# Another choice of the scan blocks whose product is taken from transposed rows

**Profile.** How to read it: one execution, slowest core, us unless ns; L and a number is a source line. 1 busy time by engine, 2 the same in 40 slices (tenths; PEclk the granted TensorE clock), 3 DMA queues, 4 the chain that set the end, 5 groups by cost and what they waited for, 6 DMA issues and landing times.

```text
span 26836.8 us, 389689 instructions
## 1 busy us (share of the span) xinstructions
PE 24470.2 (91%) x96900; PEld 13624.4 (51%) x96900; DVE 24453.3 (91%) x17369; ACT 22597.6 (84%) x52325; POOL 20734.0 (77%) x12084
## 2 busy tenths in 40 slices
PE   8999999999999999999989999999999999999999
PEld 4555554555555554555445555455555455554555
DVE  8898998899898998899889999999999999999999
ACT  8788988788788988789878898888988888988888
POOL 8677977788677977778767887777977777977778
PEclk9999999999999999999999999999999999999999
DMA  4443544344443544444434444444544444544444
GB/s 153 126 129 129 168 127 127 129 142 155 126 129 129 161 134 127 129 138 158 127 124 140 152 157 138 140 137 139 164 145 138 139 141 140 169 138 138 138 141 149
DMA packets 1414971, 3764.08 MB, mean 140 GB/s; under 512 B 205408, under 2 KB 205536, under 8 KB 1412064
## 3 DMA queue, kind: packets, MB, share of 16 engines
q1 hardware_dynamic: 1412448, 3736.17, 43.8%
HBM read 3659.85 MB, written 47.19 MB: 138 GB/s over the span
## 4 chain that ended last, share of the span: by engine, by line
PE 31%; issue 24%; DVE 23%; ACT 18%; POOL 3%; DVEq 0%; ACTq 0%; DMA 0%; POOLq 0%; SPq 0%
PE ps L801 12%; DVE ps L1423 8%; DVE arena L1428 8%; ACT arena L1202 8%; ACT arena L1136 4%; PE ps L769 4%; DVE arena L564 3%; PE ps L621 2%; POOL arena L1551 2%; PE ps L789 2%; PE ps L680 1%; PE ps L806 1%; PE ps L807 1%; PE ps L645 1%; PE ps L658 1%
## 5 line engine op out<-in xcount | busy, mean ns | idle before, releaser
L1551 POOL TENSOR_TENSOR arena<-arena 128x768 f32<-128x768 f32 x9216 | 16584.8, 1826 | 1422.9 <-DVE arena L1428 1310.3
L801 PE MATMUL ps<-arena,consts 128*128 128x384 f32 x36864 | 13633.9, 493 | 220.4 <-ACT arena L1236 179.6
L1428 DVE TENSOR_TENSOR_SCAN arena<-arena,carry,ps 128x768 f32<-128x768 f32 x6144 | 10910.0, 1805 | 415.3 <-PE ps L769 259.8
L1136 ACT ACTIVATE arena<-arena,An 128x768 f32<-128x768 f32 x9216 | 8446.4, 930 | 516.3 <-POOL arena L1551 505.5
L801 PEld LDWEIGHTS ps<-arena,consts 128*128 128x128 f32 x36864 | 6315.5, 191 | 3932.9 <-issue 430.8
L1428 DVE TENSOR_TENSOR_SCAN arena<-arena,ps 128x768 f32<-128x768 f32 x3072 | 5287.0, 1746 | 395.6 <-PE ps L769 296.7
L1423 DVE TENSOR_TENSOR ps<-ps,arena 128x768 f32<-128x768 f32 x5216 | 4920.6, 943 | 298.5 <-PE ps L789 293.8
L1202 ACT ACTIVATE arena<-arena 128x64 f32<-128x64 f32 (+1 forms) x14976 | 4266.6, 367 | 456.1 <-PE ps L769 429.8
L769 PE MATMUL ps<-consts,arena 128*128 128x128 f32 x24000 | 3386.8, 278 | 988.8 <-DVE arena L1428 755.9
L1202 ACT ACTIVATE arena<-arena,bT 128x64 f32<-128x64 f32 (+1 forms) x14592 | 4169.6, 368 | 95.5 <-PE ps L769 73.8
L769 PEld LDWEIGHTS ps<-consts,arena 128*128 128x128 f32 x24000 | 2751.8, 142 | 2819.4 <-issue 1644.1
(11 more groups left out here) (182 smaller groups left out, 19449.4 us busy)
## 6 DMA issues: line engine op xcount, KB each, us to landing
arena<-c_rows SPq DMA_DIRECT2D x6144, 384.0 KB, 3.8
arena<-c_rows SPq DMA_DIRECT2D x6144, 192.0 KB, 3.5
arena<-arena SPq DMA_DIRECT2D x384, 72.0 KB, 2.6
c_rows<-arena SPq DMA_DIRECT2D x96, 192.0 KB, 3.1
arena<-x SPq DMA_DIRECT2D x17, 864.0 KB, 4.4
arena<-mid SPq DMA_DIRECT2D x17, 864.0 KB, 4.5
mid<-arena SPq DMA_DIRECT2D x16, 864.0 KB, 4.2
out<-arena SPq DMA_DIRECT2D x16, 864.0 KB, 4.6
```

The source lines that it names most:

```text
L801: mm = pe.matmul(y_part[:, h, :], ident, hC[it % NH][:, h * SEG:(h + 1) * SEG], start=(n == 0), stop=(n == NS - 1))
L1136: act.activation(state_at[it % NW], delta[g % 2], ACT.Exp, scale=An[:, slot(s) * NS + n:slot(s) * NS + n + 1]).then_inc(sem["da_ready"], 1)
L1428: dve.tensor_tensor_scan(a[:, ::back], a[:, ::back], slots[it % 2][:, ::back], 0.0 if k == 0 else carry[:, n:n + 1], ALU.mult, ALU.add).th ...
L1551: pool.tensor_tensor(hC[it % NH], state_at[it % NW], Csb[b], ALU.mult).then_inc(sem["hc_ready"], 1)
```

**Starting point.**

- median of 3 runs: 26847.7 us (26844.5 to 26856.27)
- the profiled execution's own time: 26838.63 us
- span of its profile: 26836.8 us
- granted TensorE clock, mean: 0.971
- TensorE busy: 24470.2 us (91%)
- VectorE busy: 24453.3 us (91%)
- ScalarE busy: 22597.6 us (84%)
- GpSimd busy: 20734.0 us (77%)

**Computes.**

```python
# 192 inner channels, 16 states, 4 directions, L = 48*48 = 2304 positions
xc = silu(depthwise_conv(x @ in_proj, conv_w))
xs = cross_scan(xc)                        # rows, columns, and both reversed
dts, Bm, Cm = split(x_proj @ xs)
delta = softplus(dt_proj @ dts + dt_bias)
def step(h, inp):
    d_t, u_t, B_t, C_t = inp
    h = h * exp(d_t[..., None] * A) + (d_t * u_t)[..., None] * B_t[:, :, None, :]
    return (h, einsum('bkdn,bkn->bkd', h, C_t))
y = merge_of_directions(scan(step) + Ds * xs) * silu(z)
# then the output projection (layer 0 adds a convolution branch, layer 1 a norm),
# a residual, and a feed-forward network in rounded 8-bit values
```

**Change tried.** One line changes: which of a group's 16 blocks are turned. Mixed groups (j = 1) have 3, 4, 9, 13, 15 in place of 4, 6, 10, 13, 14. Plain groups (j = 0 and 2) have 2, 4, 6, 9, 10, 14, 15, without 13. The first group of an image keeps its own list, TURNED_FIRST.

```diff
-TURNED = {0: (2, 4, 6, 9, 10, 13, 14, 15), 1: (4, 6, 10, 13, 14), 2: (2, 4, 6, 9, 10, 13, 14, 15)}
+TURNED = {0: (2, 4, 6, 9, 10, 14, 15), 1: (3, 4, 9, 13, 15), 2: (2, 4, 6, 9, 10, 14, 15)}
 TURNED_FIRST = (6, 10, 13, 14)
```

**After the run.** Run time stayed within half a per cent, down by 0.34%.

| | before | after |
|---|---|---|
| median | 26845.42 us (26836.99 to 26856.27, 7 runs) | 26752.96 us (26747.98 to 26760.23, 7 runs) |
| ratio | | 0.9966, 95% interval 0.9954 to 0.9977 |
| span of the profile | 26836.8 us | 26749.0 us |
| VectorE busy | 24453.3 us | 24745.7 us |
| VectorE not busy (span less busy) | 2383.5 us | 2003.3 us |

The kernel became 92 us faster, where 75 us slower was forecast; the time lies inside the stated range, on its other side. VectorE is busy 292 us more and stands idle 380 us less.

The account below looks back on a forecast made before the run. GpSimd was taken as the scan stage's floor, with VectorE close to it in plain groups. Plain groups +3.5 and mixed groups -1 gave 2.5 us an image, about 80 us over 32: 26,920 us, range 26,680 to 27,130.

Parts of the forecast that it names:

- What a product costs: VectorE, 12 newly ordinary blocks an image: one added product of 943 ns each, 11.3 us an image, 362 us over 32.
- the first step that failed: Plain groups: a ninth product shrinks VectorE's idle 1.5 us to 0.5; 0.5 us on seven or so groups, 3.5 an image.
- GpSimd as the floor: Scan stage between convolution and tail: GpSimd, unchanged, is the floor, twenty operations of 1.82 us (36.4) a plain group.
- Relief of ScalarE: Plain groups: ScalarE loses some 1.85 us a block, 22 us an image; where it and TensorE lead, relief pays the product.
- The strongest way to the other side: VectorE's idle before scans comes from ScalarE running late; 4 to 5 us an image won, about 26,700 us; faster: 0.36.
- the second step that failed: Six mixed groups: count stays five, VectorE 97% busy, little to win; block 6's scaling leaves ScalarE's fifth step; -1 us an image.
- Block 15 turned: Mixed groups: block 15 now delays the next transposition; counted within the mixed groups' -1 us an image.

**Why the prediction was wrong.**

The main cause: the change made the kernel 92 us faster (26845.42 to 26752.96 us) because the new list of the mixed groups takes turned blocks away from the places where TensorE has extra work. With that list alone the kernel was 79 us faster; with block 13 of the plain groups made ordinary and nothing else it was 2 us slower, within its interval (0.9991 to 1.0011). The groups of an image are numbered 0 to 17 here, and their times are from the end of the last scan before to the end of their own last scan, summed over the 32 passes (16 images, two layers).

- **What a product costs.** Forecast: 0.943 us for each of 384 blocks. In the chain of scans a turned block takes 1.70 us and an ordinary one 2.71, so 1.01 us. Near enough. A scan of 768 columns takes 1.75 us and a product of the same size 0.943, so the scan takes 1.86 times as long. That agrees with the Trainium skill, "DVE: opcode table, instruction layouts, handler registers and perf-mode slots", section 6, by which the built-in scan runs at half throughput.
- **The plain groups, the first step that failed.** Forecast: 3.5 us an image more, by 0.5 us on each of seven or so groups, since a ninth product leaves VectorE almost without idle time and a queue in order doesn't run that full; in the other groups the relief would pay for the product. In the traces the twelve groups lost nothing: 14356.2 us before and 14351.4 after. VectorE's queue does run that full: in the kernel after it was busy 44.46 us of 45 in a stretch of plain groups (550 to 595 us). The loss came in some groups: 7, 8, 12 and 14 took 72 us more, 2.3 us an image. What was put at nothing was the gain: group 15 took 40 us less, 16 and 17 together 21, and 6 15. The idle time was taken as an average of 1.5 us a group; in fact it sat in a few blocks. In groups 10 and 11 the turned blocks 14 and 15 came at TensorE's pace of 1.95 us each and not at VectorE's 1.70; in 15 to 17 block 15 stood behind a long sum of TensorE's and took 4.53 us, and 3.53 to 3.83 after; and in group 11 and others the first broadcast came 0.6 us late behind the run of turned blocks. The product of block 13 went into such waits: 326 us more at block 13, 333 less at blocks 14, 15 and 0. That it came out even is a balance of groups and not a rule. That place decides and not the load was shown by leaving out block 4 in place of 13: 351 us slower. There the products' 388 us were nearly all paid.
- **GpSimd as the floor.** Forecast: its 36.4 us of work set a group's least time. Plain group 12 of the kernel before took 34.9 us in every image, less than that, so it isn't a floor of each group; GpSimd falls behind and catches up elsewhere. It shows at the borders: before, TensorE's sums of the states waited 39 us in all for GpSimd's products, nearly all at the ends of groups 6, 12, 13 and 14, with the next group's first broadcast behind them. That is 0.6 us of the 4.00 that the first block of group 13 took; after, it took 2.99, and none of these groups had that wait.
- **Relief of ScalarE.** Forecast: it pays where ScalarE leads. ScalarE's work fell by 663 us, and its idle time before the exponentials rose from 516.3 to 1389.9 us: most of the relief wasn't used. One group had use for it: group 6 in layer 0, where ScalarE also makes the gates, took 31 us less although it did a product more (in layer 1, without the gates there, 16 us more); TensorE's stretch at the lower granted clock behind the gates got shorter too, and the two weren't told apart. The strongest way to the other side had named ScalarE's lateness as the reason why VectorE waits for transposed products. The waits did go, but outside group 6 TensorE was the reason: it started these transposes right behind its own work before, and ScalarE had stood idle 503.5 us until TensorE's transposes made room for its next scaled product.
- **The mixed groups, the second step that failed and the one that carries the result.** Forecast: 1 us an image less, from ScalarE's crowded fifth step, and little to be won since VectorE was busy 97% there. Measured: 2.4 us an image less in groups 1 and 3 (78 us in all), and 0.1 in 2, 4 and 5. The 97% is the mean of five stretches of 45 us (217.8 of 225 us; the 44.55 and 44.58 of 45 named as the best are 99%), and such stretches hide the waits: group 1 alone, in which TensorE also makes rows of C, spent 1.8 us in blocks 7 and 8 waiting. Turning block 3 in place of 6 took 37 us out of that group alone; making the rows of C cheaper on TensorE took 49 us out of it with the old list. Group 3, in which TensorE also projects z twice and adds the first pair's sum, took 41 us less; 10 of them come with block 15 turned in place of 14, and the rest is put down to 9 in place of 10 by what was left over, without a run of its own. ScalarE's steps were no cost, as the three groups that have them too didn't move when block 6 alone was changed.
- **Block 15 turned.** Forecast: it delays the next transposition. With 15 in place of 14 no group after a mixed one grew longer.

Sum of the traces: -78 us in groups 1 and 3, -5 in the plain groups, +1 in the other mixed ones and the first, -6 outside the scan stage: -88, beside -92 in the medians. The time outside the scan stage differed by up to 36 us from trace to trace; executions with a lower mean granted clock were longer, and what moved the clock is open. That difference is as large as what single entries of the list bring, so medians can't rank single entries; the time of the groups can. Turning block 3 in place of 6 alone made the median 78 us faster too, but only 37 of them lie in a mixed group. The stated range took in the measured time, but not by the mechanism named for that side, which was ScalarE's relief.

That both TensorE and VectorE show 91% busy before told little. The Trainium skill, "Perfetto Trace Analysis", section "Identifying the Most-Contended Engine", warns that TensorE's matmul busy share isn't a measure of its headroom. This trace agrees: six transposes and four sums are given as 0.82 and 1.46 us, 2.28 together, where TensorE went through them every 1.95 us. What sorted the engines was who waited for whom, block by block.

**What to carry to other kernels.**

Where work can be moved from the engine that sets the pace to a helper that is nearly full, the place matters more than the count: moving it saves little or nothing at a step where the helper has extra work of its own, and a run of such steps goes at the helper's pace (here 1.95 us in place of 1.70). Take the time of each step in the loop, compare it with the two values that it has when nobody waits, and put the offloaded steps where the excess is zero; give an ordinary step to the places where it is not. An average idle time of a few per cent doesn't tell whether added work will be paid: here the same 388 us of products cost nothing in sum at one place and 351 us at another. And an even sum can hide a choice: one list served twelve plain groups, of which some gained 40 us by it and others lost 28. A list of its own for each kind of group may be worth more; by the table, block 13 left turned in groups 7, 8, 12 and 14 would save about 70 us, an estimate that no run here tested.

**What the runs showed of the hardware.**

The chain of a scan and the next is very regular: with nothing to wait for, blocks took 1.70 us or 2.71 us in every group with a carried state, and 1.64 or 2.65 without one. Product and scan on VectorE add 1.01 us where the product is busy for 0.943, so a product ahead of the scan lengthens the chain by some 0.07 us more than it is busy. On TensorE, six f32 transposes that the rows give as 0.82 us were followed 0.65 us later by the next matmul's start, and four f32 matmuls of 384 columns, 1.46 us in the rows, by 1.29 us: those starts, and not the widths, give the 1.95 us pace. Four f32 matmuls of 384 columns that read their input in column order (L811) started 0.64 us apart, where those in row order started 0.32 apart, both at a granted clock of 1.00. Behind a stretch of 5.4 us without work TensorE's granted clock was 0.50, and six transposes were given as 1.54 us.
